# Second attention of a small language-model tower: queries and keys of four heads from one product each, scores contracted over 32 rows in place

## The chip, the cores and the metric

The kernel runs on one core of one Trainium2 chip. The time is the device time of one execution in microseconds (us); lower is better. A core has five engines with their own instruction streams: PE (TensorE, matrix products into PSUM), ACT (ScalarE, copies and functions), DVE (VectorE), POOL (GpSimd) and SP (SyncE, which here issues DMAs). They work side by side and meet at semaphores.

## The reference

16 sequences of 512 tokens pass through a token table, a first attention, a mixture of experts, a second attention and a routed feed-forward stage. The change lies in the second attention (batch 16, 8 heads of 32 columns, 4 memory keys each, only the 32 largest scores of each query kept):

```python
qkv = (x @ w_qkv + b_qkv).reshape(b, n, 3, h, hd).transpose(2, 0, 3, 1, 4)
q, k, v = (qkv[0], qkv[1], qkv[2])
k = jnp.concatenate([k, jnp.broadcast_to(mem_k, (b, h, m, hd))], axis=2)
v = jnp.concatenate([v, jnp.broadcast_to(mem_v, (b, h, m, hd))], axis=2)
scores = jnp.einsum('bhnd,bhsd->bhns', q, k) * hd ** (-0.5) * scale
scores = jnp.where(diag, neg, scores)              # no token attends to itself
vk = jax.lax.top_k(scores, SPARSE_TOPK)[0][..., -1:]
scores = jnp.where(scores < vk, neg, scores)
attn = jax.nn.softmax(scores, axis=-1)
out = jnp.einsum('bhns,bhsd->bhnd', attn, v)
out = out.transpose(0, 2, 1, 3).reshape(b, n, h * hd)
return out @ w_proj + b_proj
```

## The kernel before

Everything is float32. The second attention and the feed-forward stage are one phase, the function `attention1_ffn`, from about 359 us to the end. It walks over 16 batches of 8 heads (128 heads, `n = b * H + hh`), and each head over 4 tiles `j` of 128 queries. The order of every engine is written out by hand; the batches 1 to 14 are a loop on each engine (`Fori`).

For one head, in order:

- SP stages (`stage`, L995 to L1004) the head's weights `w_qk`, the batch's input `x_in`, for even heads the value weights `w_vm` of two heads, and the memory values.
- PE projects (`project`, L1026 to L1032): one product over 65 rows (64 columns of x and a row of ones for the bias) gives 64 rows, 32 of queries and 32 of keys, in a PSUM tile `ps_s`. ACT copies them apart (`copy_qk`, L1204 to L1207) into rows 0 to 31 of `qT` and `kT`, whose other 96 rows were filled with zeros once, ahead of the first head (DVE, L1582 and L1583).
- PE makes the scores (`score`, L1041 to L1045), one 128x512 product for each tile, contracted over all 128 rows of `qT` and `kT`. ACT copies them to SBUF (L1230), POOL removes the diagonal (L1339).
- DVE finds the 32nd largest value of each row by rounds of MAX8 and MATCH_REPLACE8 on two tiles in turn (`step`, L1480 to L1514; `pair`, L1473, folds the two halves of a row ahead of it). This is the longest work of a head.
- POOL and ACT turn it into the masked exponential (L1427, L1235, L1434, L1240), PE transposes it (`turn_over`, L1051, L1053), ACT copies it (L1245), and PE applies it to the values (`apply`, L1063).

While DVE works on head n, PE and ACT already make the scores of head n+1, and at the end of head n they project head n+2. Between these stand the pieces of the feed-forward stage of the batch before (`side`, `ffn_step`). One of them matters below: at head 2 PE projects the attention's output (`project_out`, L1086 and L1088), and at head 3 DVE adds it to the hidden state (`add_hidden`, L1519).

PSUM: the scores and the projections share two tiles `ps_s0` and `ps_s1` in turn. Each head uses them 5 times (`RING = T + 1`), one projection and four scores, and `s_copied` counts the ACT copies that free them.

Of the kernel before, what the change touches and what calls it, by code (L numbers as in the profile page):

```python
# [53 lines left out]
def tower(nc, a, out):  # L54
    ctx = ExitStack()
    with ctx:
# [25 lines left out]
        t["w_qk"] = sb("w_qk", [D + 1, H, 2 * HD])  # L82
# [34 lines left out]
def setup(nc, a, t):  # L117

    with phase(nc) as (ctx, take):
# [23 lines left out]
            (t["w_qk"][:, :, :], a["w_qk"]),  # L143
# [59 lines left out]
        def _(dve):  # L203
# [8 lines left out]
            wq_part = t["w_qk"][:, :, 0:HD]  # L212
# [684 lines left out]
def attention1_ffn(nc, a, t, out):  # L897
# [3 lines left out]
    with phase(nc) as (ctx, take):  # L901
# [13 lines left out]
        w_qk = sb2("w_qk", [D + 1, 2 * HD])  # L915
        w_vm = sb("w_vm", [D + 1, 2, VM])
# [3 lines left out]
        qT, kT = sb2("qT", [P, S]), sb2("kT", [P, S])  # L920
# [57 lines left out]
        STAGED = (48, 32)  # L978
        RING = T + 1
        O_CREDIT, S_CREDIT = 2 * T, 2 * RING  # L980

        @block.sync
        def _(sp):
# [12 lines left out]
            def stage(b, hh):  # L996
# [17 lines left out]

            batch(0, first=True)
            batch(1, second=True)
            with sp.Fori(0, B - 2) as i:
                batch(i + 2)
            sp.wait_ge(g_sb, (B - 1) * 3)
# [6 lines left out]
        def _(pe):  # L1026
            def project(n, u, turns):
# [6 lines left out]
            def project_values():  # L1034

                for j in range(T):
                    last = nc.tensor.matmul(ps_v[:, OW + j * 2 * VM:OW + (j + 1) * 2 * VM], x_in[0][:, j * P:(j + 1) * P],
                                            w_vm[:, :, :].rearrange("p h c -> p (h c)"), start=True, stop=True)
                last.then_inc(values_ps, 1)

            def score(n, u, j):  # L1041
# [106 lines left out]
            def head(b, hh, first=False, last=False):  # L1148
# [3 lines left out]
                turns_ahead = None if last and hh >= H - 2 else turns + 1  # L1152
                last = last and hh == H - 1
                if not last:
                    score(n + 1, 1 - u, 0)
                if not first:
                    apply(n - 1, 1 - u, T - 1)
                if not last:
                    score(n + 1, 1 - u, 1)
                turn_over(n, 0)  # L1160
                side(b, (hh, 0), first_batch)
                for j in range(1, T):
                    if not last and j + 1 < T:
                        score(n + 1, 1 - u, j + 1)
# [8 lines left out]
                    if turns_ahead is not None and j + 1 == T:  # L1173
                        project(n + 2, u, turns_ahead)
                        if u == 0:
                            pe.wait_ge(v_copied, n + 2)
                            project_values()
# [6 lines left out]
            project(0, 0, 1)  # L1184
            project_values()
# [3 lines left out]
            project(1, 1, 1)  # L1189
# [473 lines left out]
```

## Time and profile before

| | |
|---|---|
| median of 3 runs | 2624.8 us (2624.76 to 2625.4) |
| profiled execution, its own time | 2619.36 us |
| its span, first to last instruction | 2617.6 us |
| granted TensorE clock over the span | 0.952 of full speed |
| busy: DVE, PE, POOL, ACT | 89%, 81%, 74%, 66% |

The profile is one execution. A busy share is an average over phases; what sets the time is read in the stretches below. "PE" rows are products, "PEld" rows the loading of their stationary operand. A float32 product shows as two MATMUL records, a transpose as one. In a row of the trace, `65*64 65x512` means 65 rows contracted, 64 stationary columns, and 512 columns streamed. PEclk, the granted clock, has two levels: 1.0 (2.4 GHz) and 0.5 (1.2 GHz); a value between is a mean over a stretch.

### The profile page before, as it was taken

How to read it: one execution, taken by the hardware profiler on the slowest of the kernel's cores; microseconds unless marked ns; L12 is line 12 of the kernel's file. 1: busy time of each engine (PE TensorE's matmuls, PEld its weight loads, DVE VectorE, ACT ScalarE, POOL GpSimd, SP SyncE). 2: the span in 40 equal slices, each digit the busy share in tenths (PEclk: the TensorE clock that was granted, in tenths of full speed). 3: DMA queues.
4: the chain of work that ended last, by engine and by line, in shares of the span. 5: the costliest groups of instructions: out<-in, count | busy, mean ns of one | idle time of the engine just before them, and what ended most of it. 6: DMA issues, size and time to landing. Idle time of an engine off the chain costs nothing.

```text
span 2617.6 us, 48377 instructions
## 1 busy us (share of the span) xinstructions
PE 2123.3 (81%) x11818; PEld 1309.1 (50%) x11818; DVE 2320.6 (89%) x8836; ACT 1733.3 (66%) x3285; POOL 1937.9 (74%) x3034
## 2 busy tenths in 40 slices
PE   3673748888888888888888889888888888888886
PEld 1221315555555555555555555555555555555554
DVE  3662969999999999999999999999999999999993
ACT  2342427777777777677777777676777776777773
POOL 6721437887787878787888787878878787878883
PEclk9886869999999999899999999999999999999997
DMA  1000100000000000000000000000000000000000
GB/s 36 16 1 12 21 8 11 11 17 11 20 10 20 8 20 10 20 8 20 10 20 10 13 15 10 20 10 19 8 20 10 20 9 19 10 20 10 20 8 13
DMA packets 58269, 37.54 MB, mean 14 GB/s; under 512 B 37804, under 2 KB 48560, under 8 KB 58129
## 3 DMA queue, kind: packets, MB, share of 16 engines
q1 hardware_dynamic: 55285, 33.53, 5.6%
q0 software_dynamic: 2048, 2.10, 0.4%
q14 instruction: 118, 0.97, 0.1%
q10 hardware_dynamic: 796, 0.58, 0.1%
q8 instruction: 22, 0.36, 0.1%
HBM read 13.91 MB, written 2.10 MB: 6 GB/s over the span
## 4 chain that ended last, share of the span: by engine, by line
DVE 42%; PE 26%; issue 8%; ACT 4%; POOL 3%; SPq 2%; DMA 1%; DVEq 1%; POOLq 0%; ACTq 0%
DVE c_largest L1512 11%; DVE c_left L1510 10%; PE c_ps_o L1063 8%; PE c_ps_s L1044 6%; DVE c_left_lesser L1502 4%; DVE c_greater L1473 4%; DVE c_greater L1504 4%; DVE c_largest L1514 4%; DVE c_greater L1500 4%; PE c_ps_t L1051 3%; ACT c_scores L1230 2%; PE c_ps_f L1088 2%; ACT c_expT L1245 2%; PE c_ps_s L1031 1%; PE c_ps_f L1095 1%
## 5 line engine op out<-in xcount | busy, mean ns | idle before, releaser
L1063 PE MATMUL c_ps_o<-c_expT,c_vals 128*33 128x128 f32 x5120 | 671.3, 279 | 267.7 <-ACT c_expT L1245 263.7
L1063 PEld LDWEIGHTS c_ps_o<-c_expT,c_vals 128*33 128x33 f32 x5120 | 529.2, 112 | 549.5 <-ACT c_expT L1245 509.2
L1434 POOL TENSOR_TENSOR c_masked<-c_scores,c_masked 128x516 f32<-128x516 f32 x512 | 655.4, 1280 | 39.5 <-ACT c_masked L1235 30.5
L1235 ACT ACTIVATE c_masked<-c_scores,c_shift 128x516 f32<-128x516 f32 x512 | 370.8, 724 | 370.4 <-POOL c_shift L1427 366.9
L1044 PE MATMUL c_ps_s<-c_kT,c_qT 128*128 128x512 f32 x1024 | 553.8, 624 | 11.7 <-ACT c_kT L1207 9.2
L1510 DVE MATCH_REPLACE8 c_left<-c_largest,c_left 128x274 f32<-128x274 f32 x1024 | 434.2, 424 | 0.0
L1512 DVE MAX8 c_largest<-c_left 128x8 f32<-128x274 f32 x1024 | 432.2, 422 | 0.0
L1353 POOL TENSOR_TENSOR c_lesser<-c_both,c_greater 128x258 int32<-128x258 int32 x512 | 375.0, 732 | 55.8 <-DVE c_greater L1473 2.4
L1240 ACT ACTIVATE c_masked<-c_masked,c_shift 128x516 f32<-128x516 f32 x512 | 370.7, 724 | 43.9 <-POOL c_masked L1434 43.7
L1230 ACT ACTIVATE c_scores<-c_ps_s 128x512 f32<-128x512 f32 x512 | 300.2, 586 | 137.0 <-PE c_ps_s L1044 137.0
L1245 ACT ACTIVATE c_expT<-c_ps_t 128x640 f32<-128x640 f32 x512 | 357.6, 698 | 19.3 <-PE c_ps_t L1053 19.2
L1345 POOL TENSOR_TENSOR c_both<-c_scores 128x258 int32<-128x258 int32 x512 | 334.4, 653 | 42.6
L1051 PE MATMUL c_ps_t<-ident,c_masked 128*128 128x128 f32 x2048 | 332.9, 286 | 9.4 <-ACT c_masked L1240 9.2
L1427 POOL TENSOR_TENSOR c_shift<-c_largest,c_factors 128x2 f32<-128x2 f32 x512 | 148.9, 291 | 233.6 <-DVE c_largest L1514 231.7
L1051 PEld LDWEIGHTS c_ps_t<-ident,c_masked 128*128 128x128 f32 x2048 | 228.1, 142 | 157.9 <-issue 134.3
L1473 DVE TENSOR_TENSOR c_greater<-c_scores 128x258 f32<-128x258 f32 x512 | 229.1, 447 | 24.2 <-POOL c_scores L1339 24.2
L1500 DVE MAX8 c_greater<-c_lesser 128x8 f32<-128x258 f32 x512 | 214.3, 419 | 36.8 <-issue 33.5
L1514 DVE MAX8 c_largest<-c_left 128x8 f32<-128x274 f32 x512 | 220.7, 431 | 0.0
L1510 DVE MATCH_REPLACE8 c_left<-c_largest,c_greater 128x274 f32<-128x274 f32 x512 | 216.9, 424 | 0.0
L1512 DVE MAX8 c_largest<-c_greater 128x8 f32<-128x274 f32 x512 | 216.5, 423 | 0.0
L1504 DVE MAX8 c_greater<-c_left_lesser 128x8 f32<-128x258 f32 x512 | 212.8, 416 | 0.0
L1502 DVE MATCH_REPLACE8 c_left_lesser<-c_greater,c_lesser 128x258 f32<-128x258 f32 x512 | 208.5, 407 | 0.0
(181 smaller groups left out, 2816.9 us busy)
## 6 DMA issues: line engine op xcount, KB each, us to landing
c_x_in<-normedT SPq DMA_DIRECT2D x128, 128.0 KB
c_w_routed<-in_w_routed SPq DMA_DIRECT2D x64, 129.0 KB, 2.0
c_w_qk<-w_qk SPq DMA_DIRECT2D x128, 16.2 KB
c_vals<-mem_v SPq DMA_DIRECT2D x128, 0.5 KB
out<-c_result SPq DMA_DIRECT2D x16, 128.0 KB, 2.0
c_w_vm<-w_vm SPq DMA_DIRECT2D x64, 18.3 KB
e_w<-in_w_b SPq DMA_DIRECT2D x32, 32.5 KB, 1.8
hidden<-in_table,token_ids POOLq DMA_INDIRECT x64
```

What stands on the lines that cost most here:

```text
L1044: nc.tensor.matmul(ps_s[(u + j + 1) % 2][:, :], qT[u][:, j * P:(j + 1) * P], kT[u][:, :], start=True, stop=True).then_inc(s_ps, 1)
L1051: nc.tensor.transpose(ps_t[j % 2][:, c * P:(c + 1) * P], masked[j % 2][:, c * P:(c + 1) * P], t["ident"][:, :])
L1063: last = nc.tensor.matmul(ps_o[0:HV, j * P:(j + 1) * P], vals[u][:, c, :], expT[j % 2][:, c, :], start=(c == 0), stop=(c == T))
L1230: nc.scalar.activation(scores[u][:, j, 0:S], ps_s[(u + j + 1) % 2][:, :], ACT.Copy).then_inc(s_copied, 1)
L1235: nc.scalar.activation(masked[j % 2][:, :], scores[u][:, j, :], ACT.Relu, scale=-STEEP, bias=shift[:, j, 1:2]).then_inc(dropped, 1)
L1240: nc.scalar.activation(masked[j % 2][:, :], masked[j % 2][:, :], ACT.Exp, bias=shift[:, j, 0:1]) \
L1245: nc.scalar.activation(expT[j % 2][:, :, :], ps_t[j % 2][:, 0:(T + 1) * P].rearrange("p (c q) -> p c q", c=T + 1), ACT.Copy).then_inc(expT ...
L1345: nc.gpsimd.tensor_tensor(both[:, j, :], scores[u][:, j, 0:HALF].bitcast(I32), scores[u][:, j, HALF:SK].bitcast(I32), ALU.add).then_inc(su ...
L1353: nc.gpsimd.tensor_tensor(lesser[:, j, :].bitcast(I32), both[:, j, :], greater[:, j, 0:HALF].bitcast(I32), ALU.subtract).then_inc(lesser_r ...
L1434: nc.gpsimd.tensor_tensor(masked[j % 2][:, :], scores[u][:, j, :], masked[j % 2][:, :], ALU.subtract) \
L1510: link(lane, nc.vector.match_replace(left[lane][:, :], eight, source, REMOVED))
L1512: link(lane, nc.vector.max(eight, source))
```

## The change

`w_qk` is split into `w_q` and `w_k`, each with the 8 x 32 columns of all heads side by side. `project(b, c)` makes two products with 128 stationary columns, one for the queries and one for the keys of four heads (`c` is 0 for heads 0 to 3, and 1 for heads 4 to 7). ACT copies each whole (128 x 512), and head `hh` lies in rows 32 * (hh % 4) and the 31 behind them of `qT` and `kT`, of which there is now one each. A score contracts over these 32 rows. The weights are read where they lie in SBUF and no longer staged; the input is staged twice a batch (`x_in0` for heads 0 to 3, `x_in1` for heads 4 to 7), the first one at once at the start of the phase. The PSUM tiles are used 18 times for four heads: two projections, 16 scores.

```diff
-        qT, kT = sb2("qT", [P, S]), sb2("kT", [P, S])
+        qT, kT = sb("qT", [P, S]), sb("kT", [P, S])
...
+        FOUR = 4 * T + 2
+        O_CREDIT, S_CREDIT = 2 * T, 2
+        def score_use(b, hh, j):
+            return (b * 2 + hh // 4) * FOUR + 2 + hh % 4 * T + j
...
+            def stage_x(b, c):
+                sp.dma_start(x_in[c][0:D, :], t["normedT"][0:D, bass.ds(b * S, S)]).then_inc(staged[c], 16)
-                sp.wait_ge(s_copied, (b * H + hh + 1) * RING)
-                sp.dma_start(w_qk[u][:, :], t["w_qk"][:, hh, :]).then_inc(staged[u], 16)
-                sp.dma_start(x_in[u][0:D, :], t["normedT"][0:D, bass.ds(b * S, S)]).then_inc(staged[u], 16)
-                if u == 0:
-                    sp.dma_start(w_vm[:, :, :], t["w_vm"][:, hh:hh + 2, :]).then_inc(staged[u], 16)
+                if hh == 0:
+                    if not first:
+                        sp.wait_ge(values_ps, b * 4)
+                    stage_x(b, 1)
+                elif hh == 4 and not last:
+                    sp.wait_ge(values_ps, b * 4 + 2)
+                    stage_x(b + 1, 0)
...
-                pe.wait_ge(staged[u], turns * STAGED[u])
-                pe.wait_ge(s_copied, n * RING - 1 + S_CREDIT)
-                nc.tensor.matmul(ps_s[u][0:2 * HD, :], w_qk[u][:, :], x_in[u][:, :], start=True, stop=True) \
-                    .then_inc(s_ps, 1)
+                four = slice(c * 4 * HD, (c + 1) * 4 * HD)
+                pe.wait_ge(staged[c], b * 16 + 16)
+                pe.wait_ge(s_copied, (b * 2 + c) * FOUR - 1 + S_CREDIT)
+                nc.tensor.matmul(ps_s[0][:, :], t["w_q"][:, four], x_in[c][:, :], start=True, stop=True).then_inc(s_ps, 1)
+                pe.wait_ge(s_copied, (b * 2 + c) * FOUR + S_CREDIT)
+                nc.tensor.matmul(ps_s[1][:, :], t["w_k"][:, four], x_in[c][:, :], start=True, stop=True).then_inc(s_ps, 1)
...
-                pe.wait_ge(s_copied, n * RING + max(j, 1) + S_CREDIT)
-                nc.tensor.matmul(ps_s[(u + j + 1) % 2][:, :], qT[u][:, j * P:(j + 1) * P], kT[u][:, :],
+                use, ours = score_use(b, hh, j), slice(hh % 4 * HD, (hh % 4 + 1) * HD)
+                pe.wait_ge(s_copied, use - 1 + (hh % 4 == 0 and j == 0) + S_CREDIT)
+                nc.tensor.matmul(ps_s[j % 2][:, :], qT[ours, j * P:(j + 1) * P], kT[ours, :],
                                  start=True, stop=True).then_inc(s_ps, 1)
...
-                nc.scalar.activation(qT[u][0:HD, :], ps_s[u][0:HD, :], ACT.Copy)
-                nc.scalar.activation(kT[u][0:HD, :], ps_s[u][HD:2 * HD, :], ACT.Copy).then_inc(s_copied, 1)
+                nc.scalar.activation(qT[:, :], ps_s[0][:, :], ACT.Copy).then_inc(s_copied, 1)
+                act.wait_ge(s_ps, (b * 2 + c) * FOUR + 2)
+                nc.scalar.activation(kT[:, :], ps_s[1][:, :], ACT.Copy).then_inc(s_copied, 1)
...
-                nc.vector.memset(qT[u][:, :], 0.0)
-                nc.vector.memset(kT[u][:, :], 0.0)
```

The projection stands on PE at the end of heads 2 and 6 alone (`project(b, 1)` and `project(b + 1, 0)`), and `copy_qk` on ACT at the end of the same heads.

PE in batch 0, head 5, tiles 2 and 3, before: a projection for head 7 stands between the transposes of tile 2 and the product with the values (buffer numbers stand behind the names, `c_` in front of them):

```order
L1044 MATMUL c_ps_s0<-c_kT0,c_qT0 128x512
L1063 MATMUL c_ps_o<-c_expT1,c_vals1 33x128 x5
L1051 MATMUL c_ps_t<-ident,c_masked0 128x128 x4
L1053 MATMUL c_ps_t<-ident,c_masked0 4x128
L1031 MATMUL c_ps_s1<-c_x_in1,c_w_qk1 64x512
L1063 MATMUL c_ps_o<-c_expT0,c_vals1 33x128 x5
```

The same place after the change:

```order
L1058 MATMUL c_ps_s1<-c_kT,c_qT 128x512
L1077 MATMUL c_ps_o<-c_expT1,c_vals1 33x128 x5
L1065 MATMUL c_ps_t<-ident,c_masked0 128x128 x4
L1067 MATMUL c_ps_t<-ident,c_masked0 4x128
L1077 MATMUL c_ps_o<-c_expT0,c_vals1 33x128 x5
```

The projection is gone from heads 0, 1, 3, 4, 5 and 7; everything else keeps its place.

PE in batch 0, head 6, tiles 2 and 3, and the first score of the next head, before (c_w_qk0 is the staged weight of the next batch's head 0):

```order
L1053 MATMUL c_ps_t<-ident,c_masked0 4x128
L1031 MATMUL c_ps_s0<-c_x_in0,c_w_qk0 64x512
L1037 MATMUL c_ps_v<-c_w_vm,c_x_in0 128x72 x4
L1063 MATMUL c_ps_o<-c_expT0,c_vals0 33x128 x5
L1051 MATMUL c_ps_t<-ident,c_masked1 128x128 x4
L1053 MATMUL c_ps_t<-ident,c_masked1 4x128
L1044 MATMUL c_ps_s1<-c_kT0,c_qT0 128x512
```

The same place after:

```order
L1067 MATMUL c_ps_t<-ident,c_masked0 4x128
L1042 MATMUL c_ps_s0<-c_x_in0,w_q 128x512
L1044 MATMUL c_ps_s1<-c_x_in0,w_k 128x512
L1050 MATMUL c_ps_v<-w_vm,c_x_in0 128x72 x4
L1077 MATMUL c_ps_o<-c_expT0,c_vals0 33x128 x5
L1065 MATMUL c_ps_t<-ident,c_masked1 128x128 x4
L1067 MATMUL c_ps_t<-ident,c_masked1 4x128
L1058 MATMUL c_ps_s0<-c_kT,c_qT 128x512
```

At heads 2 and 6 two products stand where one stood, and the second one takes the tile that the last score of the head before them used.

DVE at the start of the phase, before:

```order
L1580 MEMSET c_x_in0 1x512
L1581 MEMSET c_vals0 128x165
L1582 MEMSET c_qT0 128x512
L1583 MEMSET c_kT0 128x512
L1584 MEMSET c_ps_t 128x128
```

After:

```order
L1597 MEMSET c_x_in0 1x512
L1598 MEMSET c_vals0 128x165
L1599 MEMSET c_ps_t 128x128
```

Two of the five are gone, and the same two for buffer 1; all other engines wait for the end of these fills.

## Rows read from the trace of the kernel before

**Rows 1.** The page: busy time of each engine.
```profile
PE 2123.3 (81%) x11818; PEld 1309.1 (50%) x11818; DVE 2320.6 (89%) x8836; ACT 1733.3 (66%) x3285; POOL 1937.9 (74%) x3034
```
**Rows 2.** Busy time by stretches: the second attention, one batch disturbed, one undisturbed.
```profile
400.00:2560.00 2160.00, 1859.40 (x10859) 1184.76 (x10857) 2066.76 (x7728) 1584.95 (x2967) 1749.64 (x2809) 0.98 0.06 14
976.90:1117.20 140.30, 123.92 (x695) 79.22 (x694) 131.65 (x492) 101.11 (x189) 111.78 (x180) 0.94 0.06 14
1391.34:1528.34 137.00, 117.02 (x695) 74.75 (x694) 131.29 (x492) 100.70 (x189) 111.48 (x180) 1.00 0.06 14
```
**Rows 3.** DVE's waits in the second attention: us in total, times, longest.
```profile
DVE c_h L1519 <- PE c_ps_f L1088: 57.2, 16, 10.1
DVE c_greater L1500 <- issue: 33.5, 13, 3.0
```
**Rows 4.** Timeline of PE and DVE ahead of L1519: start, duration, engine, line.
```profile
1519.48 1.27 PE L1063 MATMUL c_ps_o<-c_expT,c_vals 128*33 128x128 f32 x10
...
1523.19 1.08 PE L1044 MATMUL c_ps_s<-c_kT,c_qT 128*128 128x512 f32 x2
...
1528.34 0.42 DVE L1519 TENSOR_TENSOR c_h<-c_ps_f,hidden 128x256 f32<-128x256 f32 x1 [2.98 <-PE c_ps_f L1088]
```
**Rows 5.** Groups of PE and ACT by shape, 400 to 2618 us: busy, mean ns.
```profile
L1063 PE MATMUL c_ps_o<-c_expT,c_vals 128*33 128x128 f32 x5100 | 667.8, 279 | 267.7 <-ACT c_expT L1245 263.7
L1044 PE MATMUL c_ps_s<-c_kT,c_qT 128*128 128x512 f32 x1008 | 543.7, 621 | 10.4 <-ACT c_kT L1207 7.9
L1031 PE MATMUL c_ps_s<-c_x_in,c_w_qk 65*64 65x512 f32 x250 | 133.9, 617 | 19.8 <-DMA c_x_in<-normedT 11.4 <-ACT c_scores L1230 8.4
...
L1207 ACT ACTIVATE c_kT<-c_ps_s 32x512 f32<-32x512 f32 x126 | 74.2, 589 | 1.5
L1206 ACT ACTIVATE c_qT<-c_ps_s 32x512 f32<-32x512 f32 x126 | 72.3, 574 | 17.5 <-PE c_ps_s L1031 17.3
```
**Rows 6.** Busy time by short stretches around a fall of the clock, and elsewhere.
```profile
975.40:978.80 3.40, 3.40 (x20) 2.30 (x20) 1.91 (x8) 1.92 (x4) 1.83 (x4) 0.96 0.00 0
978.80:982.20 3.40, 3.40 (x16) 2.64 (x15) 3.40 (x17) 0.97 (x3) 1.32 (x3) 0.53 0.00 0
1513.00:1516.40 3.40, 2.12 (x14) 1.22 (x12) 3.40 (x14) 2.74 (x5) 3.22 (x5) 1.00 0.00 0
1516.40:1519.80 3.40, 3.34 (x18) 1.79 (x17) 3.40 (x14) 2.83 (x5) 3.19 (x6) 1.00 0.10 23
```
**Rows 7.** Timeline of PE ahead of that fall.
```profile
975.61 0.43 PE L1086 MATMUL c_ps_f<-b_proj,ones_row 1*128 1x64 f32 x2
...
976.56 1.07 PE L1031 MATMUL c_ps_s<-c_x_in,c_w_qk 65*64 65x512 f32 x2
977.56 1.11 PE L1037 MATMUL c_ps_v<-c_w_vm,c_x_in 65*128 65x72 f32 x8
```
**Rows 8.** Timeline of PE at the low clock, another batch.
```profile
930.59 2.20 PE L1063 MATMUL c_ps_o<-c_expT,c_vals 128*33 128x128 f32 x10 [1.28 <-ACT c_expT L1245]
932.72 1.84 PE L1044 MATMUL c_ps_s<-c_kT,c_qT 128*128 128x512 f32 x2
```
**Rows 9.** Busy time in the first attention.
```profile
40.00:200.00 160.00, 110.85 (x406) 43.79 (x406) 95.61 (x400) 63.95 (x170) 80.04 (x85) 0.84 0.05 10
```
**Rows 10.** Timeline of the start of the second attention.
```profile
360.41 0.48 DVE L1583 MEMSET c_kT<- 128x512 f32 x1
...
364.05 0.06 DVE L1589 MEMSET c_vals<- 4x1 f32 x1
...
367.83 1.97 PE L1031 MATMUL c_ps_s<-c_x_in,c_w_qk 65*64 65x512 f32 x2 [10.49 <-DMA c_w_vm<-w_vm]
...
371.51 5.18 PE L1044 MATMUL c_ps_s<-c_kT,c_qT 128*128 128x512 f32 x8
```
**Rows 11.** Timeline of the first score of head 4 and its copy.
```profile
1531.86 1.02 PE L1044 MATMUL c_ps_s<-c_kT,c_qT 128*128 128x512 f32 x2
...
1533.15 0.58 ACT L1230 ACTIVATE c_scores<-c_ps_s 128x512 f32<-128x512 f32 x1
```

More of the change, by code:

```diff
@@ L1013, in batch @@
                         load(b - 1)
+            stage_x(0, 0)
             batch(0, first=True)
             batch(1, second=True)
-            with sp.Fori(0, B - 2) as i:
+            with sp.Fori(0, B - 3) as i:
                 batch(i + 2)
+            batch(B - 1, last=True)
             sp.wait_ge(g_sb, (B - 1) * 3)
@@ L1151, in head @@
                 first_batch, first = first, first and hh == 0
-                turns_ahead = None if last and hh >= H - 2 else turns + 1
+                ahead = not (last and hh >= H - 2)
                 last = last and hh == H - 1
                 if not last:
-                    score(n + 1, 1 - u, 0)
+                    score(b, hh + 1, 0)
                 if not first:
@@ L1158, in head @@
                 if not last:
-                    score(n + 1, 1 - u, 1)
+                    score(b, hh + 1, 1)
                 turn_over(n, 0)
@@ L1163, in head @@
                     if not last and j + 1 < T:
-                        score(n + 1, 1 - u, j + 1)
+                        score(b, hh + 1, j + 1)
                     if j == 1:
@@ L1172, in head @@
                             pe.sem_inc(v_ps, 1)
[L1173 to L1177, printed above, removed]
+                    if ahead and u == 0 and j + 1 == T:
+                        if hh == 2:
+                            project(b, 1)
+                        elif hh == 6:
+                            project(b + 1, 0)
+                        pe.wait_ge(v_copied, n + 2)
+                        project_values((hh + 2) % H)
                     apply(n, u, j - 1, turns)
@@ L1183, in _ @@
             pe.sem_inc(pv_done, O_CREDIT)
-            project(0, 0, 1)
-            project_values()
+            project(0, 0)
+            project_values(0)
             pe.sem_inc(v_ps, 1)
@@ L1226, in copy_memory, with copy_scores @@
                 nc.scalar.activation(scores[u][:, :, S:SK], vm(u, HD, VM), ACT.Copy).then_inc(memory_copied, 1)
-            def copy_scores(n, u, j):
-                act.wait_ge(s_ps, n * RING + j + 2)
-                nc.scalar.activation(scores[u][:, j, 0:S], ps_s[(u + j + 1) % 2][:, :], ACT.Copy).then_inc(s_copied, 1)
+            def copy_scores(b, hh, j):
+                act.wait_ge(s_ps, score_use(b, hh, j) + 1)
+                nc.scalar.activation(scores[hh % 2][:, j, 0:S], ps_s[j % 2][:, :], ACT.Copy).then_inc(s_copied, 1)
             def drop(n, u, j):
@@ L1307, in head @@
                     side(b, (hh, j), first_batch)
-                if ahead:
-                    copy_qk(n + 2, u)
+                if hh == 2:
+                    copy_qk(b, 1)
+                elif hh == 6 and ahead:
+                    copy_qk(b + 1, 0)
             act.wait_ge(made, 1)
@@ L1333, in _, with exclude_self @@
         def _(pool):
-            def exclude_self(n, u, j):
-                own = scores[u][:, j, j * P:(j + 1) * P]
-                pool.wait_ge(s_copied, n * RING + j + 2 + S_CREDIT)
+            def exclude_self(b, hh, j):
+                own = scores[hh % 2][:, j, j * P:(j + 1) * P]
+                pool.wait_ge(s_copied, score_use(b, hh, j) + 1 + S_CREDIT)
                 pool.sem_inc(gate["pool"], 1)
```

42 lines of the change are left out of this document (19 added, 23 removed).

## The prediction

> **What bounds the kernel now.** I read the busy shares first, then the stretches, then DVE's waits, and then the place where they arise. The page has DVE at 2320.6 us of 2617.6 and PE at 2123.3 [rows 1]. In the second attention DVE is busy 2067 of 2160 us, PE 1859 at a mean clock of 0.98 [rows 2]. The reader is to see there that DVE is the bound, and that PE stands close behind it. An undisturbed batch, from one L1519 to the next, takes 137.0 us: DVE works 131.3, PE 117.0, and PE is idle for 20.0, or 2.5 us a head [rows 2]. DVE waits only twice a batch: 16 times for `project_out` (57.2 us in all, some 3 us each) and 13 times about 2.6 us where its loop turns over [rows 3]. 131.3 + 3.0 + 2.6 is 136.9, so nothing else in a batch costs time. The wait for `project_out` comes from PE: from 1519.48 on it goes through product after product, among them one score (1523.19), until DVE starts at 1528.34 [rows 4]. There is no projection and no copy of queries or keys in that chain.
>
> **The change part by part.**
> *Projections, PE.* 128 become 64 (32 pairs of two). A projection holds PE for about 1.0 us (two records of 617 ns, which overlap a little [rows 5]). That frees 64 us, or 4 us in each batch. DVE is the bound, and idle time of PE grows from 20 to 24 us a batch: worth 0.
> *Copies, ACT.* 256 copies of 32 rows (574 and 589 ns [rows 5]) become 64 of 128 rows. A copy of 512 columns takes about the same for 32 rows as for 128 (the copy in rows 11 has 128 rows and takes 0.58 us), so ACT loses 192 x 0.58 = 111 us of work. ACT is busy 100.7 of 137 us [rows 2], is not in the chain to L1519, and so this is worth 0 too. Nor are the weights that SP no longer stages waited for inside a batch.
> *Start of the phase.* DVE's four memsets of `qT` and `kT` (0.48 us each, some 0.53 with the gap behind) go. The fills ended at 364.1, the DMAs waited for that, and PE, which waited for the last of them, began at 367.83 [rows 10]. Afterwards the input is staged at once and the weights lie ready, so PE begins when the fills end: about 364.1 - 2.1 = 362.0, 5.8 us earlier. It then makes two projections where it made one, and at the low clock one takes 1.97 us [rows 10]. First scores: 3.9 us earlier than 371.51. I take -4; a floor of -6 and a ceiling of 0 if another wait takes over.
> *The hand-over at heads 2 and 6.* PE makes one product more (1.0 us) ahead of the first score of the next head, and the second one waits for the copy of the last score. Before, that first score began at 1531.86 and ended at 1532.88, and ACT came for it at 1533.15 [rows 11]: 0.3 us of slack. So each hand-over is late by 0 to 0.7 us. 31 of them: 0 to 22 us, of which I take 6, as DVE has more work in hand than ACT shows.
> *The scores themselves.* 512 columns take 617 ns a record over 65 rows and 621 over 128 [rows 5]: the rows contracted don't set a product's time. So 32 rows take what 128 take, 0 us.
> The end of a product overlaps the next one: ten records of L1063, 279 ns each, take 1.27 us [rows 4, 5], so they start 0.11 apart, and 0.17 is overlapped tail. If PE had to empty itself between a product over 32 rows and one over 128, that would be 8 x 0.17 = 1.4 us of PE in a head, which its idle 2.5 + 0.5 us cover on the whole; in the chain to L1519 stands one score, 0.34 us x 15 = 5 us. I take 0 and keep 5.
> The Trainium skill ("TensorEngine Tiling (Array Packing)", Key Properties) says that a change of the tiling mode drains the engine, which speaks for the 5 us; rows here cannot show it, since all of PE's work in a head before is over 65 or more rows, but for small transposes.
>
> *The clock, on which the forecast rests.* PE's 117 us of 137 fit only at the full clock. Rows 6 and 7 show what the clock falls behind. From 975.4 to 978.8 PE was busy for all of the 3.40 us, and yet the clock fell right behind it, to 0.53 in the next stretch. What PE did there were `project_out` with a product over 1 row (L1086), a projection over 65 rows and values over 65 rows [rows 7]. From 1513.0 to 1516.4 PE was busy for only 2.12 us, all of it over 128 rows, and the clock held at 1.00, there and behind it [rows 6]. So being busy does not hold the clock; work over few rows counts for less.
> In the kernel before a score has 128 rows, 96 of them zeros, and it held the clock all the same. The scores are 544 us of PE [rows 5], a quarter of its work, and they drop from 128 to 32 rows. Few stretches of a head are free of them. The clock will therefore fall in every batch, many times.
>
> *What a fall costs.* At the low clock a score takes 1.84 us and ten records of `apply` 2.20, against 1.08 and 1.27 [rows 4, 8]: PE needs about 1.72 times as long, and of each us at the low clock 0.42 is lost. Idle time of PE makes up for some of it. The batch from 976.90 took 140.3 us, 3.3 more than the undisturbed one, at a mean clock of 0.94, which is 12% or 16.8 us at the low level [rows 2]: 0.20 us for each us. So the price is 0.20 to 0.42; where falls come close together less idle time lies between them, and I take 0.30.
> How much of the phase will be at the low clock? At least the present share (0.98, so 4%), at most all of it. The nearest row in which much of PE's work is over 64 rows is the first attention, with a mean clock of 0.84, or 32% low, at a PE busy for 110.9 of 160 us [rows 9]. PE is busier here, so I take a little less, 30%: 650 us of 2160, at 0.30 = 195 us, less the 15 us or so that the present falls cost: +180.
> Sum: the profiled execution took 2619.4 us. 2619 - 4 + 6 + 180 = 2801. The runs had a median 5.4 us above it, so 2806.
>
> **Rivals.**
> *A, the clock holds.* PE is busy as before, only 3% less, and if busy time is what counts, nothing changes: 2624.8 - 4 + 6, about 2627, and between 2615 and 2640. Against it stands the stretch with 3.40 of 3.40 us busy [rows 6].
> The Trainium skill has this reading: by "TensorE: Matmul & The Clock Gate", Part 1, the clock gate is set "based on how busy the PE has been recently", and its table of goals says that a product over 32 rows takes the time of one over 128. By that the time would be that of A; the pair in rows 6 does not agree.
> *B, faster.* If the clock holds, and PE's 4 us a batch reach the place ahead of L1519, so that DVE's wait there goes: 15 x 3 us = 45, or 2575 to 2600. For it speaks that PE is the engine waited for; against it, that the projection at head 1 ends long before the chain of rows 4, and PE was idle for 1.3 of the 3.4 us from 1513.0 on, between that projection and this chain [rows 6].
> *C, PE becomes the bound.* If PE is at the low clock for over half of the time, it needs, of 117 - 4 = 113 us at the full clock, 113 / (1 - 0.42 x 0.5) = 143 us in a batch, more than DVE: each batch then costs at least 6 us by that alone, on top of the waits (0.30 x 1080 = 324 us): 2990 and more, and with the low clock throughout 113 x 1.72 = 194 us a batch, or 3530. For it: the falls feed on themselves only if the low clock persists; against it, at the low clock PE is busy all the time, and in rows 6 to 8 the clock came back after a few us.
> *D, the change is not what it says* can be left out: the order of the engines shows all of it.
>
> **How the numbers follow.** The forecast (falls in every batch, 10% to 50% of the time at the low clock) has 0.79: its own range is 2650 (10%: 216 us at 0.20 is 43, less 15) to 2990 (50% at 0.35, 378 us). C has 0.06, A 0.10, B 0.05. The range for 8 in 10 reaches from 2630, the upper part of A, to 2990. This kernel's measurement tells some 0.2%, 5 us, from no change: faster than that B and 0.02 of A, within it 0.05 of A, the rest slower.
>
> **What would show it.** In the profile after: a granted clock over the span of 0.80 to 0.88 instead of 0.952, with digits 5 to 8 through the whole second attention; scores that take 1.8 to 2.0 us in part of the heads, their mean up from 621 ns a record; PE busier in us though it has less to do; DVE's new waits at L1473 for scores and L1500, and longer ones at L1519. ACT's copies of queries and keys at 64, about 37 us. The first score at about 367.6. The forecast is wrong if the clock stays at 0.95 or more; then a time of 2615 to 2640 would show that only the clock was misjudged. A clock of 0.85 with a time under 2650 would show that the price of a fall was.

## The result, and the profile after

The change makes the kernel slower: 3356.7 us (median of 4 runs: 3315.3, 3340.95, 3372.5 and 3385.4) against 2625.1 (4 runs). A run over 1.5% above the fastest of its kernel counts as a slow state and is left out of ratios and differences: the last two here, and the 3547.5 us of the kernel with 32 rows below. The ratio is 1.268 (95% interval 1.259 to 1.276). The profiled execution is the one of 3340.95 us. The direction of the forecast was right; its size, 2806 and at most 2990, was not.

The page of the kernel after, busy times, the granted clock in 40 slices (in tenths of full speed), and the chain of work that ended last, by engine:

```profile
PE 2950.8 (88%) x11690; PEld 1713.3 (51%) x11690; DVE 2350.1 (70%) x8832; ACT 1645.8 (49%) x3093; POOL 1974.8 (59%) x3034
PEclk8868566676656667676777676665766676676777
PE 82%; ACT 5%; issue 2%; DVE 0%; POOL 0%; DMA 0%; ACTq 0%; POOLq 0%; DVEq 0%
```

DVE works about as long as before, 2350 us for 2321 [rows 1], and that is now 70% of the span; PE has gone from 2123 [rows 1] to 2951, with less to compute, and holds 82% of the chain. The granted clock over the span is 0.684, where the forecast named 0.80 to 0.88. The stretches of the same kernel, the phase and two batches from one addition to the hidden state (L1536, before L1519) to the next; the last number but two is the clock:

```profile
400.00:3280.00 2880.00, 2676.59 (x10728) 1584.41 (x10725) 2099.65 (x7733) 1496.87 (x2774) 1785.11 (x2808) 0.67 0.02 5
1193.95:1376.28 182.33, 169.43 (x687) 100.17 (x686) 133.24 (x491) 95.34 (x177) 113.79 (x179) 0.68 0.02 5
1376.28:1556.24 179.96, 167.24 (x687) 100.05 (x686) 133.32 (x491) 95.36 (x177) 113.81 (x179) 0.69 0.02 5
```

The phase grew by 720 us, from 2160 [rows 2] to 2880: PE's busy time by 817, while its idle time shrank by 97. Its mean clock is 0.67 where it was 0.98. With two levels, 1.0 and 0.5, that is 66% of the phase at the low one, some 1900 us. A batch takes 180 us where it took 137, and PE is busy in 167 of them.

PE's groups (busy us, mean ns of one record), and DVE's waits, both of the kernel after:

```profile
L1077 PE MATMUL c_ps_o<-c_expT,c_vals 128*33 128x128 f32 x5104 | 915.0, 345 | 206.2 <-ACT c_expT L1261 205.7
L1058 PE MATMUL c_ps_s<-c_kT,c_qT 32*128 32x512 f32 x1008 | 852.0, 937 | 0.0
L1065 PE MATMUL c_ps_t<-ident,c_masked 128*128 128x128 f32 x2040 | 492.5, 386 | 0.0
...
L1042 PE MATMUL c_ps_s<-c_x_in,w_q 65*128 65x512 f32 x62 | 44.8, 813 | 0.0
L1044 PE MATMUL c_ps_s<-c_x_in,w_k 65*128 65x512 f32 x62 | 43.3, 789 | 0.0
```

```profile
DVE c_greater L1490 <- POOL c_scores L1356: 555.1, 334, 5.6
DVE c_h L1536 <- PE c_ps_f L1102: 190.6, 16, 13.6
```

The scores took 544 us [rows 5] and take 852, some 30% of PE's work. But the product with the values, which the change does not touch, went from 668 [rows 5] to 915. What the scores do to the clock is paid by everything that PE runs. DVE now waits 334 times for scores (L1490). POOL is named, but POOL waits for ACT's copy and ACT for PE, as the chain shows.

PE in a short stretch, with a fall of the clock, then the clock by stretches:

```profile
1509.53 1.12 PE L1058 MATMUL c_ps_s<-c_kT,c_qT 32*128 32x512 f32 x2
1511.94 1.28 PE L1077 MATMUL c_ps_o<-c_expT,c_vals 128*33 128x128 f32 x10 [1.28 <-ACT c_expT L1261]
1513.15 1.60 PE L1058 MATMUL c_ps_s<-c_kT,c_qT 32*128 32x512 f32 x2
1514.67 1.11 PE L1065 MATMUL c_ps_t<-ident,c_masked 128*128 128x128 f32 x4
...
1515.93 2.07 PE L1058 MATMUL c_ps_s<-c_kT,c_qT 32*128 32x512 f32 x2
...
1518.50 2.34 PE L1077 MATMUL c_ps_o<-c_expT,c_vals 128*33 128x128 f32 x10
...
1528.33 1.28 PE L1077 MATMUL c_ps_o<-c_expT,c_vals 128*33 128x128 f32 x10 [0.79 <-ACT c_expT L1261]
```

```profile
1509.50:1513.10 3.60, 2.32 (x13) 1.30 (x12) 3.34 (x13) 1.96 (x4) 2.66 (x5) 1.00 0.00 0
1513.10:1516.50 3.40, 3.40 (x10) 1.62 (x9) 3.40 (x13) 2.10 (x4) 2.58 (x4) 0.58 0.17 39
1516.50:1520.00 3.50, 3.50 (x14) 1.76 (x13) 3.50 (x14) 2.40 (x6) 3.35 (x7) 0.50 0.43 113
1520.00:1524.00 4.00, 4.00 (x11) 1.68 (x9) 3.91 (x16) 1.86 (x3) 2.52 (x6) 0.50 0.13 33
1524.00:1527.50 3.50, 3.50 (x16) 2.43 (x15) 2.04 (x8) 0.67 (x2) 3.23 (x5) 0.53 0.00 0
```

A score goes from 1.12 to 2.07 us, the product with the values from 1.28 to 2.34. From 1513.1 to 1527.5 PE is busy for every us, and the clock stays at the low level nearly throughout. Ahead of that, with 2.32 of 3.60 us busy, it was at full speed.

### The profile page after: what moved, and what is told of

Read it like the earlier page. It is cut to its first block, busy times and chain, and to the rows that moved or that the text cites. A ratio compares the mean times of both kernels' runs of the same rounds, so it can differ in the third digit from the quotient of the medians.

```text
span 3338.9 us, 47409 instructions
## 1 busy us (share of the span) xinstructions
PE 2950.8 (88%) x11690; PEld 1713.3 (51%) x11690; DVE 2350.1 (70%) x8832; ACT 1645.8 (49%) x3093; POOL 1974.8 (59%) x3034
## 4 chain that ended last, share of the span: by engine, by line
PE 82%; ACT 5%; issue 2%; DVE 0%; POOL 0%; DMA 0%; ACTq 0%; POOLq 0%; DVEq 0%
PE c_ps_o L1077 27%; PE c_ps_s L1058 25%; PE c_ps_t L1065 14%; ACT c_expT L1261 4%; PE c_ps_t L1067 3%; PE c_ps_v L1086 2%; PE c_ps_v L1050 2%; PE c_ps_f L1102 2%; PE c_ps_s L1042 1%; PE c_ps_s L1044 1%; PE c_ps_f L1100 1%; PE c_ps_f L1109 1%; PE c_ps_f L1115 1%; PE c_ps_f L1114 1%; PE c_ps_f L1138 1%
## 5 line engine op out<-in xcount | busy, mean ns | idle before, releaser
L1077 PE MATMUL c_ps_o<-c_expT,c_vals 128*33 128x128 f32 x5120 | 918.6, 345 | 206.2 <-ACT c_expT L1261 205.7
L1077 PEld LDWEIGHTS c_ps_o<-c_expT,c_vals 128*33 128x33 f32 x5120 | 667.5, 140 | 569.7 <-ACT c_expT L1261 358.5
L1058 PE MATMUL c_ps_s<-c_kT,c_qT 32*128 32x512 f32 x1024 | 866.1, 940 | 0.0
L1490 DVE TENSOR_TENSOR c_greater<-c_scores 128x258 f32<-128x258 f32 x512 | 232.0, 453 | 575.2 <-POOL c_scores L1356 572.6
L1065 PE MATMUL c_ps_t<-ident,c_masked 128*128 128x128 f32 x2048 | 494.7, 387 | 10.1 <-ACT c_masked L1256 10.1
L1065 PEld LDWEIGHTS c_ps_t<-ident,c_masked 128*128 128x128 f32 x2048 | 319.2, 193 | 302.1 <-issue 290.2
L1362 POOL TENSOR_TENSOR c_both<-c_scores 128x258 int32<-128x258 int32 x512 | 422.5, 825 | 42.7
L1356 POOL TENSOR_SCALAR_AFFINE_SELECT c_scores<-c_scores 128x128 f32<-128x128 f32 x512 | 149.7, 292 | 390.3 <-ACT c_scores L1246 378.5
L1058 PEld LDWEIGHTS c_ps_s<-c_kT,c_qT 32*128 32x128 f32 x1024 | 208.9, 252 | 170.8 <-issue 158.4
```

Of the source, the lines that this page charges most:

```text
L1058: nc.tensor.matmul(ps_s[j % 2][:, :], qT[ours, j * P:(j + 1) * P], kT[ours, :], start=True, stop=True).then_inc(s_ps, 1)
L1065: nc.tensor.transpose(ps_t[j % 2][:, c * P:(c + 1) * P], masked[j % 2][:, c * P:(c + 1) * P], t["ident"][:, :])
L1077: last = nc.tensor.matmul(ps_o[0:HV, j * P:(j + 1) * P], vals[u][:, c, :], expT[j % 2][:, c, :], start=(c == 0), stop=(c == T))
L1362: nc.gpsimd.tensor_tensor(both[:, j, :], scores[u][:, j, 0:HALF].bitcast(I32), scores[u][:, j, HALF:SK].bitcast(I32), ALU.add).then_inc(su ...
```

## The experiments

Two theories stood against each other. One: the clock falls because a score streams over 32 rows, whatever else changed. Two: something else of the change makes PE late (the joint projections, the tiles that are handed over at heads 2 and 6, one `qT` and `kT` for all heads).

**The score's rows alone, in the kernel before.** The 96 rows of zeros are no longer read; nothing else changes:

```diff
-  nc.tensor.matmul(ps_s[(u + j + 1) % 2][:, :], qT[u][:, j * P:(j + 1) * P], kT[u][:, :],
+  nc.tensor.matmul(ps_s[(u + j + 1) % 2][:, :], qT[u][0:32, j * P:(j + 1) * P], kT[u][0:32, :],
```

> The kernel before, in which only the score product reads rows 0 to 31 of qT and kT instead of all 128 (the other 96 are zeros, so the scores are the same). If the rows contracted decide the clock, this one line brings nearly all of the loss: 3250 to 3450 us, mean granted clock 0.66 to 0.72 over the span, second score record still about 0.59 us at the high clock. If the loss comes from the joint projection, the hand-over of the two PSUM tiles or the single qT and kT, this stays at 2625 us with a clock of 0.95. If products over 32 rows are only longer by themselves (0.1 us each, as the interval of their two records at the high clock in the changed kernel shows, 0.53 against 0.43), it is 2640 to 2690 us at a clock of 0.95.

Measured: 3481.7 us, the profiled run, and 3547.5. The clock over the span is 0.66, as expected, and the time above the 3450 that were expected at most. Its phase, with the clock behind the busy times, and DVE's wait for scores:

```profile
400.00:3419.00 3019.00, 2857.57 (x10856) 1638.66 (x10855) 2100.42 (x7738) 1609.71 (x2963) 1788.88 (x2811) 0.64 0.04 10
```

```profile
DVE c_greater L1473 <- POOL c_scores L1339: 697.2, 346, 9.2
```

One slice of two operands costs 858 us (3481.7 less 2623.3). It is slower even than the whole change. Its PE is busy for 181 us more in the phase (2857.57 less 2676.59). The 128 projections that it still makes take 165 us where the 64 of the change take 88, and that is 77 of the 181; the rest goes with the lower clock, 0.64 for 0.67.

**All of the change but the rows.** The scores of the changed kernel read all 128 rows. This kernel leaves out the separation of the heads (each score is the sum of four heads' scores), so it serves for its time alone:

```diff
-  nc.tensor.matmul(ps_s[j % 2][:, :], qT[ours, j * P:(j + 1) * P], kT[ours, :],
+  nc.tensor.matmul(ps_s[j % 2][:, :], qT[:, j * P:(j + 1) * P], kT[:, :],
```

> The changed kernel, in which the score product contracts over all 128 rows of qT and kT, so that the scores of four heads are summed (this changes what is computed: every head gets the sum of four heads' scores); number, order and columns of all products as in the changed kernel. If rows decide the clock: 2615 to 2640 us, clock 0.93 or more. If the structure of the change is at fault: above 3200 us, clock as in the changed kernel. If both count, between; the wait of DVE at its pairing for scores, some 15 us or more in all, would then be what the hand-over at heads 2 and 6 costs.

Measured: 2628.6 us, ratio 1.0022 (1.0009 to 1.0035). Its phase, and two of DVE's waits:

```profile
400.00:2563.00 2163.00, 1757.07 (x10703) 1171.53 (x10704) 2060.40 (x7707) 1473.14 (x2769) 1744.06 (x2802) 0.99 0.03 7
```

```profile
DVE c_h L1536 <- PE c_ps_f L1102: 59.3, 16, 10.4
DVE c_greater L1490 <- POOL c_scores L1356: 21.4, 24, 1.1
```

The clock is back at 0.99 and with it all of the time but 5 us. Theory two is left with these 5 us.

**The same with the work kept whole.** Four query tiles, in each of which one head's 32 rows are filled and the other 96 are zeros:

```diff
-  qT, kT = sb("qT", [P, S]), sb("kT", [P, S])
+  qT, kT = [sb(f"qT{k}", [P, S]) for k in range(4)], sb("kT", [P, S])
...
-  nc.scalar.activation(qT[:, :], ps_s[0][:, :], ACT.Copy).then_inc(s_copied, 1)
+  for k in range(4):
+      rows = slice(k * HD, (k + 1) * HD)
+      last = nc.scalar.activation(qT[k][rows, :], ps_s[0][rows, :], ACT.Copy)
+  last.then_inc(s_copied, 1)
...
-  nc.tensor.matmul(ps_s[j % 2][:, :], qT[ours, j * P:(j + 1) * P], kT[ours, :],
+  nc.tensor.matmul(ps_s[j % 2][:, :], qT[hh % 4][:, j * P:(j + 1) * P], kT[:, :],
...
+  for k in range(4):
+      nc.vector.memset(qT[k][:, :], 0.0)
```

> The changed kernel with four query tiles, each with the 32 rows of its own head filled and zeros in the other 96, against the one key tile with four heads: the same scores, contracted over 128 rows. ACT copies the queries in four pieces of 32 rows (5 copies for four heads instead of 2; before 8), and four more tiles are zeroed at the start. If rows decide the clock: 2615 to 2640 us at a clock of 0.93 or more, PE 4 us a batch less busy than before. If structure is at fault: above 3200 us. The three more copies at heads 2 and 6 could cost up to 1.8 us each time, 30 times 1.8 is 54, so up to 2680 us by that alone.

Measured: 2632.9 us, ratio 1.0039 (1.0022 to 1.0057), clock of the phase 0.99. This is the change's joint projection with the clock kept, and it is no gain: DVE was the bound, as the forecast had it.

**How much with how many rows.** The first experiment with `0:64` and with `0:96`:

> The kernel before with the score product over rows 0 to 63. If the clock follows the rows contracted by degrees: between, 2700 to 3000 us at a clock of 0.78 to 0.90. If 32 rows are special as a mode of the engine and 64 are not: 2625 us. If any product over less than 128 rows counts alike: as with 32 rows, above 3250 us.

> The kernel before with the score product over rows 0 to 95. With the time at 2625 (128 rows), 2755 (64) and 3515 (32), rows that count one by one give a little over 2625: 2635 to 2680 us, clock 0.92 to 0.95. If products over less than 128 rows cost something as such (a mode that is changed, weights loaded later), it is as with 64 rows less only part of the clock's share: 2680 us or more, with the two records of a score 0.53 us apart instead of 0.43.

Measured: 2754.8 us for 64 rows, ratio 1.050 (1.047 to 1.053); 2639.1 for 96, ratio 1.0054 (1.0037 to 1.0072). The phase of each, and a score at the full clock of each, 64 rows first:

```profile
400.00:2699.00 2299.00, 2069.85 (x10865) 1275.56 (x10864) 2073.64 (x7729) 1588.24 (x2965) 1761.18 (x2809) 0.91 0.06 13
```

```profile
1503.38 1.12 PE L1044 MATMUL c_ps_s<-c_kT,c_qT 64*128 64x512 f32 x2
```

```profile
400.00:2574.00 2174.00, 1892.30 (x10852) 1205.69 (x10851) 2067.26 (x7722) 1584.47 (x2961) 1752.91 (x2807) 0.97 0.06 14
```

```profile
1504.12 1.02 PE L1044 MATMUL c_ps_s<-c_kT,c_qT 96*128 96x512 f32 x2
```

The clock falls off by degrees, 0.97, 0.91 and 0.64 for 96, 64 and 32 rows. It also settles what carries the fall. Behind transposes and at the full clock, a score over 64 or 32 rows (1509.53 above) holds PE for 1.12 us, one over 96 or 128 for 1.02 [rows 11]. The place counts: behind the product with the values, a score over 128 rows takes 1.12 us too, in the kernel before:

```profile
1516.53 1.12 PE L1044 MATMUL c_ps_s<-c_kT,c_qT 128*128 128x512 f32 x2
```

There the transposes that follow start 0.96 us behind it, and 1.05 us behind one over 64 rows. So a score over 64 or 32 rows costs about 0.1 us more in either place. If this small halt made the clock fall, 64 rows would fare like 32; it has 0.91 where that has 0.64.

**Fewer rows in some heads only,** in the kernel before: in heads 0 to 3, and in the odd heads. The row count is passed to `score`:

```diff
+  rows = HD if (hh + 1) % H < 4 else P        # the second kernel: HD if hh % 2 == 0 else P
...
-  score(n + 1, 1 - u, 0)
+  score(n + 1, 1 - u, 0, rows)
```

> The kernel before with the score product over 32 rows for heads 0 to 3 of each batch and over 128 rows for heads 4 to 7. If the clock answers within some microseconds to the work just done: two halves to each batch, low clock (mean some 0.65) while heads of the first kind are made and 1.0 in the second, and half of the loss of the kernel with 32 rows everywhere, 2625 + 445 = 3070 us, or somewhat less as DVE's idle time is taken up at the borders. If the mean over a batch decides (80 rows, between 64 at 2755 and 96 at 2639): 2660 to 2720 us, clock even over the batch.

> The same number of 32-row scores, but every second head: 32 rows for the odd heads, 128 for the even ones. If the clock answers at once to what was just done, a head with 32 rows costs as much as in the kernel with two halves: about 3070 us. If idle time of PE in the good heads makes up for the bad ones, or the clock comes back in each good head: clearly less, 2750 to 2950 us. Mean over a batch: as the other, 2660 to 2720.

Measured: 3026.7 us for heads 0 to 3, ratio 1.153 (1.151 to 1.155), and 2990.4 for the odd heads, 1.139 (1.137 to 1.141). The second lies between the two outcomes named for it, 3070 and 2950 at most. Stretches of the first, in turn 32-row heads, 128-row heads, 32-row heads:

```profile
1326.30:1426.50 100.20, 95.08 (x353) 55.24 (x353) 65.73 (x243) 50.47 (x91) 56.20 (x90) 0.62 0.06 13
1426.50:1493.00 66.50, 58.58 (x344) 36.77 (x342) 66.18 (x250) 51.24 (x98) 56.16 (x91) 0.98 0.04 10
1493.00:1586.40 93.40, 88.27 (x354) 51.73 (x353) 65.45 (x241) 50.21 (x91) 55.87 (x90) 0.67 0.06 14
```

The clock changes with the heads, 0.62, 0.98, 0.67, in one execution: half a batch takes 100.2 us, the other half 66.5. So what counts is what PE does at the time; a half with scores over 128 rows runs as in the kernel before, next to one that does not.

**More work over 128 rows beside the scores.** The changed kernel with its four full transposes of a tile each made twice:

```diff
-  for c in range(T):
+  for c in [*range(T), *range(T)]:
```

> The changed kernel, in which every full transpose of the masked exponentials is done twice into the same place (the result is the same): 8192 bytes of nothing new for the result, but 4 more products over 128 rows for each tile, 1.8 us a head at the high clock, 3.4 us at the low one. If PE is simply short of time, it gets slower than the changed kernel: 3357 + 128 x 1.8 = 3587 us or more. If the low clock is what costs, and it falls and stays for want of work over many rows, the added work over 128 rows holds the clock up more of the time: under 3250 us, with a clock of 0.75 or more, although PE has more to do.

Measured: 3632.3 us, ratio to the kernel before 1.384 (1.377 to 1.391). This is the first outcome named, PE short of time. The second, in which the added work over 128 rows holds the clock up (under 3250 us, a clock of 0.75 or more), did not come. Its phase:

```profile
400.00:3547.00 3147.00, 2901.52 (x12769) 1861.61 (x12768) 2095.27 (x7737) 1500.12 (x2780) 1789.86 (x2811) 0.70 0.02 5
```

The clock rose from 0.67 to 0.70 and no more; PE's work grew by 225 us and the phase by 267. PE is the bound here, so the added work is paid in full. The Trainium skill ("TensorE: Matmul & The Clock Gate", Part 4) says that a transpose does not count as work for the clock as a product does. The small rise agrees with it; no run here doubled products over 128 rows instead, so the rule is not shown.

**Rows of zeros for the other products.** If rows count, then the projections over 65 rows, behind which the kernel before also lost its clock [rows 6, 7], should gain from zeros too. Weights and input are padded to 128 rows, in the kernel before and in the one with four query tiles:

```diff
-  w_qk = sb2("w_qk", [D + 1, 2 * HD])
-  w_vm = sb("w_vm", [D + 1, 2, VM])
-  x_in = sb2("x_in", [D + 1, S])
+  w_qk = sb2("w_qk", [P, 2 * HD])
+  w_vm = sb("w_vm", [P, 2, VM])
+  x_in = sb2("x_in", [P, S])
...
-  nc.vector.memset(x_in[u][D:D + 1, :], 1.0)
+  nc.vector.memset(x_in[u][D:P, :], 0.0).then_inc(zeroed, 1)
...
+  dve.wait_ge(zeroed, 2)
+  for u in range(2):
+      nc.vector.memset(x_in[u][D:D + 1, :], 1.0)
```

> The kernel before with the projections of queries, keys and values contracted over 128 rows instead of 65: x_in and the weights have 63 more rows of zeros, everything else is the same. Work over more rows is no more work for the result. If the rows contracted decide the clock, the falls in the second attention get fewer (before: some 80 us at the low clock behind 400 us), and the time goes down by up to the 13 us that the disturbed batches cost: 2608 to 2620 us. If rows of zeros count for nothing, or only scores matter: 2623 to 2626 us. If the larger staging transfers (128 rows instead of 65) delay the projection: 2626 to 2635 us.

> The kernel with four zero-masked query tiles (scores over 128 rows, right for every head), with the projections padded to 128 rows as well, and the zeros of the four query tiles written by GpSimd beside VectorE's fills instead of behind them. Against the masked kernel's 2633 us the start is 2 to 3 us earlier, and the falls of the clock get fewer (up to -10 us): 2615 to 2630 us. If it lands under 2620 it beats both kernels. If the rows of the projections don't matter: 2629 to 2632 us.

Measured: 2615.6 us, ratio 0.9966 (0.9953 to 0.9979), for the kernel before, at a clock over the span of 0.956 to 0.959 in its 5 runs, where the 17 runs of the kernel before beside them had 0.942 to 0.952. The joint one took 2629.0, ratio 1.0017 (1.0008 to 1.0026). That is the outcome named for the case that the rows of the projections don't matter (2629 to 2632): 4 us under its unpadded form, of which the earlier start was to give 2 to 3. So the padding helped the kernel before and hardly the joint one, whose clock was 0.952 to 0.956 without it and 0.952 to 0.958 with it. With the clock about as high in both, the joint form stays 13 us behind; that is the price of joining the projections and of the four copies of the queries together.

**The bias products,** too, which contract over 1 row (L1086). First together with the padding and with the first input staged at once, then alone:

```diff
-  nc.tensor.matmul(ps_rows[:, j, :], t["ones_row"][:, :], t["b_proj"][:, :], start=True, stop=False)
+  nc.tensor.matmul(ps_rows[:, j, :], t["ones"][:, :], t["b_proj"][:, :], start=True, stop=False)
```

(`ones` is 128 x 128; `b_proj` and `b_out` have 127 rows of zeros below the bias.)

> The kernel before with all projections padded to 128 rows (2616 us), with two more edits: the one-row bias products of the output projections are made over 128 rows as well (a tile of ones against weights with 127 rows of zeros), and the input and weights of the first head are staged at once at the start of the phase instead of behind VectorE's fills. The second edit lets PE begin about 364.2 instead of 367.8: -3.5 us. The first one takes away the last work of few rows ahead of the falls at head 3: 0 to -3 us. 2609 to 2614 us. If the first staging was hidden and the bias rows don't matter: 2615 to 2617 us.

> The kernel before with one edit: the bias products of project_out and give_out contract over 128 rows (a tile of ones against the bias with 127 rows of zeros) instead of 1 row. In the kernel with all three paddings and the early staging (2594 us) four of project_out's tiles took 1.29 us a pair where they take 1.80 here, and DVE's waits at L1519 fell from 54 to 35 us. If the products over 1 row are what makes the neighbouring weight loads late, that shows with this edit alone: DVE waits for project_out 35 to 40 us instead of 57, and 2600 to 2610 us. If most of the gain was the early staging or the falls of the clock: 2618 to 2624 us.

Measured: 2593.7 us (2593.3 to 2594.4), ratio 0.9881 (0.9864 to 0.9897), faster than both kernels and than I expected; the bias products alone 2611.0, ratio 0.9944 (0.9925 to 0.9964), a little above the 2600 to 2610 expected. `project_out` in the kernel before, and then in the one with all three edits, with DVE's wait for it there and with the bias products alone:

```profile
1521.39 0.43 PE L1086 MATMUL c_ps_f<-b_proj,ones_row 1*128 1x64 f32 x2
1521.75 0.66 PE L1088 MATMUL c_ps_f<-w_proj,c_attendedT 128*128 128x64 f32 x4
1522.33 0.43 PE L1086 MATMUL c_ps_f<-b_proj,ones_row 1*128 1x64 f32 x2
1522.69 0.66 PE L1088 MATMUL c_ps_f<-w_proj,c_attendedT 128*128 128x64 f32 x4
```

```profile
1510.06 0.33 PE L1089 MATMUL c_ps_f<-b_proj,ones 128*128 128x64 f32 x2
1510.23 0.61 PE L1091 MATMUL c_ps_f<-w_proj,c_attendedT 128*128 128x64 f32 x4
1510.68 0.39 PE L1089 MATMUL c_ps_f<-b_proj,ones 128*128 128x64 f32 x2
1510.90 0.61 PE L1091 MATMUL c_ps_f<-w_proj,c_attendedT 128*128 128x64 f32 x4
1511.35 1.08 PE L1047 MATMUL c_ps_s<-c_kT,c_qT 128*128 128x512 f32 x2
```

```profile
DVE c_h L1522 <- PE c_ps_f L1091: 34.9, 16, 9.1
DVE c_h L1521 <- PE c_ps_f L1090: 41.8, 16, 9.1
```

Two tiles take 1.29 us (1510.06 to 1511.35) where they took 1.80 (1521.39 to the score at 1523.19 [rows 4]), at the same full clock, though 127 more rows are streamed. The pair stands twice in the chain ahead of DVE's addition, whose wait falls from 57.2 us [rows 3] to 34.9, and with the bias products alone to 41.8. There the pair takes 1.29 us as well, and the clock over the span (0.946 in the profiled run) is no higher than before, so this gain does not come from the clock. The rest of the best kernel is less clear. Padding alone gave 8 us, the bias products 12, and together with the early staging they give 31; the start accounts for some 2 of that. The runs hold a hint: of the six with the bias products alone, five took 2605.8 to 2611.7 us at a clock of 0.946 to 0.949, and one took 2596.0 at 0.955, which is the clock of all four runs with the three edits (0.955 and 0.956). So the remaining gain goes with the higher clock; that the padding brings it there is not shown by an experiment of its own.

## Why the prediction was right or wrong

*What bounds the kernel before: right.* With the clock held, four projections fewer per batch and up to 192 copies fewer were worth nothing (1.0022 and 1.0039).

*The start, -4 us: right with the clock held; 2.3 us in the changed kernel.* In the kernel before (first) and after, DVE's first fill and its first search:

```profile
359.05 0.48 DVE L1580 MEMSET c_x_in<- 1x512 f32 x1 [3.04 <-PEq L114]
...
379.76 0.43 DVE L1500 MAX8 c_greater<-c_lesser 128x8 f32<-128x258 f32 x1 [3.27 <-POOL c_lesser L1353]
```

```profile
360.95 0.48 DVE L1597 MEMSET c_x_in<- 1x512 f32 x1 [3.03 <-PEq L114]
...
364.14 2.05 PE L1042 MATMUL c_ps_s<-c_x_in,w_q 65*128 65x512 f32 x2 [4.90 <-DMA c_x_in<-normedT]
...
369.44 9.95 PE L1058 MATMUL c_ps_s<-c_kT,c_qT 32*128 32x512 f32 x12
...
379.34 0.43 DVE L1517 MAX8 c_greater<-c_lesser 128x8 f32<-128x258 f32 x1 [4.51 <-POOL c_lesser L1370]
```

This execution entered the phase 1.9 us later, so the times are taken from the first fill. PE began 3.2 us behind it instead of 8.8 (5.6 earlier; 5.8 was forecast), and the first score came 8.5 instead of 12.5 behind it (4.0; forecast 3.9). DVE kept only 2.3 of them. The same kernel with scores over 128 rows keeps 3.8 of them (its first fill stands at 359.39):

```profile
376.33 0.43 DVE L1517 MAX8 c_greater<-c_lesser 128x8 f32<-128x258 f32 x1 [3.26 <-POOL c_lesser L1370]
```

Its first six scores take 7.59 us, where the six over 32 rows above take 9.95, and that accounts for the missing part.

*The hand-over, +6 in bounds of 0 to 22: right.* With the clock held, DVE's wait for scores is 21.4 us; in the same view before it was 12.6:

```profile
DVE c_greater L1473 <- POOL c_scores L1339: 12.6, 25, 1.5
```

Of the 24 waits with the clock held, 14 are of 1.08 us, each 8.4 us behind the start of the projections at the end of head 6; behind those of head 2 there is none. The 9 us between 21.4 and 12.6, and 2 more at the addition to the hidden state (59.3 for 57.2 [rows 3]), stand against 4 saved at the start: 7 us, where the ratio of 1.0022 is 6.

*The scores' own length, 0 to 5: the reading "32 rows take what 128 take" was off by a little.* A 32-row score costs about 0.1 us more at the full clock. Over 512 scores this is 50 us of PE. PE's idle time would have covered it had the clock held; with PE as the bound it is paid, and stands in the price of a low us below. The Trainium skill's table of goals ("TensorE: Matmul & The Clock Gate", "Why this matters for your kernels") says that a product over 32 rows takes as long as one over 128; behind transposes it took 1.12 us here against 1.02, 10% longer.

*The clock: the mechanism right, its share mis-sized. This is the step that failed.* The forecast took the low clock for 30% of the phase, by the nearest row, the first attention [rows 9]. It was 66%. In that stretch PE is busy for 69% of the time, and its products over few rows are over 64:

```profile
L458 PE MATMUL a_ps_sc<-a_mixT,a_xT 64*128 64x512 f32 x128 | 43.0, 679 | 5.6 <-ACT a_mixT L524 4.8 <-ACT room L529 0.8
```

These are 43 of its 111 us; most of the rest is over 128 rows. Here some 30% of PE's work ran over 32, and the 64-row run shows what the difference is: 0.91 against 0.64. The number of rows should have been the scale, and the row I leaned on was for a number of rows twice as high. I also went down from its 32% to 30% because PE is busier here, against my own reading of rows 6 that being busy does not hold the clock. Where DVE would wait was named rightly. The price of a us at the low clock, 0.30 in bounds of 0.20 to 0.42, was taken too low within its bounds. By runs, from the clock of the phase and the spans of the profiled runs:

| kernel | rows of a score | clock | us at the low level | added to the span | per added low us |
|---|---|---|---|---|---|
| before | 128 | 0.98 | 86 | 0 | |
| 96 rows | 96 | 0.97 | 130 | 17 | see below |
| 64 rows | 64 | 0.91 | 414 | 142 | 0.43 |
| odd heads | 32 and 128 | 0.81 | 961 | 372 | 0.42 |
| heads 0 to 3 | 32 and 128 | 0.79 | 1077 | 408 | 0.41 |
| after | 32 | 0.67 | 1901 | 721 | 0.40 |
| 32 rows in before | 32 | 0.64 | 2174 | 862 | 0.41 |

(The clocks are rounded to a hundredth, too coarse for 96 rows. By the clocks over the whole span, 0.936 against 0.952, that kernel has 86 us more at the low level, and 17 / 86 = 0.20.) So the lightest dose costs 0.20, as a single fall did in the kernel before, where PE's idle time made up for half; from 414 us at the low level on the price is 0.4. Of the 541 us between the forecast's 195 and the 736 measured (721 and the 15 of the old falls), the share carries (1901 - 650) x 0.30 = 375, and the price, taken after it, 1901 x 0.087 = 166, with the small terms in it.

*Rival A, the clock held by busy time:* excluded by one slice of operands, and by 14 us of unbroken work, nearly all at the low level. The Trainium skill ("TensorE: Matmul & The Clock Gate", Part 1) reads the clock from how busy the engine has been; the runs with 32 rows do not agree with that reading.

*Rival B, faster:* it did not come with the clock held either. DVE's wait at the addition to the hidden state was 59.3 us, not less than the 57.2 [rows 3] before, so PE's freed time did not reach it.

*Rival C, PE becomes the bound:* this is what happened, and it had 0.06. The time lies between its two figures, 2990 and 3530. (Its own terms, 324 us of waits less 15 and 16 batches of 6 us, add up to some 3030 and not to 2990.) The reason given against it was that PE is busy all the time at the low clock, and that the clock had come back within a few us. Being busy did not bring it back: from 1513.1 to 1527.5 it stayed low beside scores over 32 rows. C's arithmetic was even short. It has 0.42 of each low us lost, and a batch at 63% low would need 113 / (1 - 0.42 x 0.63) = 154 us of PE; it was busy for 167 to 169. By the rows above, the product with the values loses (2.34 - 1.28) / 2.34 = 0.45 and a score 0.46, and the 32 scores of a batch are 3 us longer at the full clock: (113 + 3) / (1 - 0.45 x 0.63) = 162. The last 5 us or so stay open.

## What to carry to other kernels

A slice that dropped rows of zeros from a matrix product saved nothing on TensorE here, and cost the clock of all that ran beside it; look at the number of contracted rows of the products that fill PE, not at its busy share alone. Where a product has few rows and PE stands on or near the path, filling its operands with zeros to 128 rows is worth a run: it gave 0.3% and 0.6% here, and 1.2% for both with an earlier start. A cost taken from the nearest row of a trace needs the variable that sets it to be near too: here the nearest stretch had twice the rows.

## What the runs showed of the hardware

- Rows of zeros hold the clock as rows of data do: with scores over 128 rows of which 96 are zeros in both operands the phase has 0.98, with 96 zeros in one operand alone 0.99, with all 128 filled 0.99; over the 32 rows alone it has 0.64.
- The clock follows what is contracted by degrees (0.97, 0.91, 0.64 for 96, 64, 32 rows), and within a batch from one group of heads to the next.
- Behind transposes and at the full clock, a float32 product with 512 columns takes 1.12 us over 32 or 64 rows and 1.02 over 96 or 128. A product over 1 row between products over 128 makes a pair of tiles 0.5 us longer than one that streams 127 rows of zeros.
- The low clock costs 0.4 us for each us that PE spends in it, in kernels that spend from 414 to 2174 us there, and 0.20 in the kernel with 96 rows.
